# A mixture-of-experts kernel on one core: expert activations turned by VectorE block transposes, rows loaded whole and turned by TensorE

### What does this kernel compute?

```python
x  = inputs                                  # 4 x 512 x 512, float32
xn = layernorm(x)
out = x + attention(xn) + experts(xn)        # attention: conv, 16 heads, blocks of 128, output projection
# experts: H, F, E, K = 512, 800, 8, 2
top_vals, top_idx = top_k(softmax(xt @ gate_w.T), K); top_vals /= sum(top_vals)
act = silu(xt @ w1[e].T) * (xt @ w3[e].T)    # F = 800 columns
y   = sum over the chosen e of w_full[t, e] * (act @ w2[e].T)
```

### What was edited?

The `act` tile now has its columns in another order (the short chunk of 32 columns, kept three times, comes first), and the weights are packed to suit. VectorE transposes it with 16 instructions of 32 partitions by 7 x 32 elements, straight into an area of two adjoining PSUM banks; the DMA to `actr` and the seven TensorE transposes go. ScalarE makes the high part with one instruction instead of two, VectorE the low part with two instead of three. The rows of a tile are loaded by one plain DMA, and TensorE transposes them with four instructions between `up(n, 1)` and the down products; VectorE's transpose of them goes. The order of work on ScalarE and VectorE changes with that.

```diff
-        banks = [... psum_tensor(f"bank{i}", [P, 512], F32)) for i in range(8)]
+        banks = [... psum_tensor(f"bank{i}", [P, 512], F32)) for i in range(6)]
+        t["two_banks"] = ctx.enter_context(nc.psum_tensor("banks6_7", [P, 1024], F32))
+        banks += [t["two_banks"][:, 0:512], t["two_banks"][:, 512:1024]]
...
+            def transpose_rows(n):
+                pe.wait_ge(row_loaded, n * 16)
+                for c in range(DC):
+                    last = nc.tensor.transpose(xT[:, c * P:(c + 1) * P].bitcast(F32R), xrow[:, c * P:(c + 1) * P],
+                                               t["identr"][:])
+                last.then_inc(xT_done, 1)
...
-            def transpose_act(n):
-                pe.wait_ge(act_moved, n * 16)
-                for c in range(AC):
-                    ...
-                    last = nc.tensor.transpose(bank[0:cols.stop - cols.start, o:o + P].bitcast(F32R), actr[:, cols],
-                                               t["identr"][:])
-                last.then_inc(aT_done, 1)
...
                 up(n, 0, base, at)
-                if before:
-                    transpose_act(n)
                 up(n, 1, base, at)
+                if after:
+                    transpose_rows(n + 2)
                 if before:
                     down(n, *place(n - 1))
...
             def load_rows(n):
-                rows = xg_d[bass.ds(n * P, P), :].rearrange("(i b) (c j a) -> j b c i a", i=4, j=4, c=DC)
-                for j in range(4):
-                    a.dma_start(xrow[32 * j:32 * (j + 1), :].rearrange("b (c i a) -> b c i a", c=DC, i=4), rows[j])\
-                        .then_inc(row_loaded, 16)
+                a.dma_start(xrow[:].bitcast(F32), xg_d[bass.ds(n * P, P), :]).then_inc(row_loaded, 16)
...
             def hi_aT(n):
-                a.wait_ge(aT_done, n)
-                s.activation(aTh[:, 0:3, :], tA[:, 0:3 * P].rearrange("p (c t) -> p c t", c=3), ACT.Copy)
-                s.activation(aTh[:, 3:AC, :], tB[:].rearrange("p (c t) -> p c t", c=4), ACT.Copy).then_inc(aT_hi, 1)
+                a.wait_ge(act_turned, n)
+                if not isinstance(n, int) or n > 1:
+                    a.wait_ge(y_done, n - 1)
+                s.activation(aTh[:], aT[:], ACT.Copy).then_inc(aT_hi, 1)
...
-            def move_act(n):
-                a.wait_ge(actA, n + 1)
-                a.wait_ge(actB, n + 1)
-                a.dma_start(actr[:].bitcast(F32), act[:]).then_inc(act_moved, 16)
...
-            def turn_x(n):
-                ...
-                v.transpose(tX[:], xrow[:]).then_inc(x_turned, 1)
+            def turn_act(n):
+                d.wait_ge(actA, n + 1)
+                d.wait_ge(actB, n + 1)
+                if not isinstance(n, int) or n:
+                    d.wait_ge(aT_hi, n)
+                    d.wait_ge(aT_lo, n)
+                for i in range(4):
+                    for j in range(4):
+                        last = v.transpose(aT[32 * j:32 * (j + 1), :, 32 * i:32 * (i + 1)],
+                                           act[32 * i:32 * (i + 1), :].rearrange("p (c f) -> p c f", c=AC)
+                                           [:, :, 32 * j:32 * (j + 1)])
+                last.then_inc(act_turned, 1)
...
             def tile(n, before=True, after=True):      # VectorE
-                if after:
-                    turn_x(n + 2)
-                up_part(n, 0)
                 if before:
                     lo_aT(n)
-                up_part(n, 1)
+                up_part(n, 0)
                 if after:
                     lo_xT(n + 2)
+                up_part(n, 1)
+                turn_act(n)
```

More of the change, by code:

```diff
@@ L150, in build @@
         t["first_loaded"] = ctx.enter_context(nc.semaphore("first_loaded"))
-        banks = [ctx.enter_context(nc.psum_tensor(f"bank{i}", [P, 512], F32)) for i in range(8)]
+        banks = [ctx.enter_context(nc.psum_tensor(f"bank{i}", [P, 512], F32)) for i in range(6)]
+        t["two_banks"] = ctx.enter_context(nc.psum_tensor("banks6_7", [P, 1024], F32))
+        banks += [t["two_banks"][:, 0:512], t["two_banks"][:, 512:1024]]
         weights = (conv_w, columns, wq, wk, wv, bv, wo, proj_w, proj_b)
@@ L1042, in experts_block @@
         whi, wlo = sb("whi", [P, 2 * WCOLS], F32R), sb("wlo", [P, 2 * WCOLS], F32R)
-        xrow = sb("xrow", [P, DM])
+        xrow = sb("xrow", [P, DM], F32R)
         xTh, xTl = sb("xTh", [P, DC, P], F32R), sb("xTl", [P, DC, P], F32R)
-        act, actr = sb("act", [P, AC * P]), sb("actr", [P, AC * P], F32R)
+        act = sb("act", [P, AC * P])
+        aT = t["two_banks"][:, 0:AC * P].rearrange("p (c t) -> p c t", c=AC)
         aTh, aTl = sb("aTh", [P, AC, P], F32R), sb("aTl", [P, AC - 1, P], F32R)
         ysb = sb("ysb", [P, DM])
-        hA1, hA3, hB1, hB3, tA, tB, tX, yP = banks
+        hA1, hA3, hB1, hB3, xT, yP = banks[0:6]
         pool_turns, sp_turns = sem("pool_turns"), sem("sp_turns")
@@ L1055, in experts_block @@
         row_loaded = sem("row_loaded")
-        x_turned, xT_hi, xT_lo = sem("x_turned"), sem("xT_hi"), sem("xT_lo")
+        xT_done, xT_hi, xT_lo = sem("xT_done"), sem("xT_hi"), sem("xT_lo")
         hA_done, hB_done = sem("hA_done"), sem("hB_done")
         siluA, siluB, actA, actB = sem("siluA"), sem("siluB"), sem("actA"), sem("actB")
-        act_moved = sem("act_moved")
-        aT_done, aT_hi, aT_lo = sem("aT_done"), sem("aT_hi"), sem("aT_lo")
+        act_turned, aT_hi, aT_lo = sem("act_turned"), sem("aT_hi"), sem("aT_lo")
         y_done, y_copied, y_stored = sem("y_done"), sem("y_copied"), t["y_stored"]
@@ L1165, in _ @@
             mm = nc.tensor.matmul
+            def transpose_rows(n):
[4 more added lines that the diff above has]
+                last.then_inc(xT_done, 1)
             def up(n, part, base, at):
                 f = (FA, FB)[part]
+                if not isinstance(n, int) or n:
+                    pe.wait_ge((actA, actB)[part], n)
                 for w in range(2):
@@ L1177, in up @@
                 last.then_inc((hA_done, hB_done)[part], 1)
-            def transpose_act(n):
-                pe.wait_ge(act_moved, n * 16)
-                for c in range(AC):
-                    bank, o = (tA, c * P) if c < 3 else (tB, (c - 3) * P)
-                    cols = slice(c * P, (c + 1) * P) if c < AC - 1 else slice(FF, FF + 3 * FLAST)
-                    last = nc.tensor.transpose(bank[0:cols.stop - cols.start, o:o + P].bitcast(F32R), actr[:, cols],
-                                               t["identr"][:])
-                last.then_inc(aT_done, 1)
             def down(n, base, at):
@@ L1197, in down @@
                     w = bass.ds(at + (PIECE_AT[4] + c * DM), DM)
-                    three_passes(nc, yP[:, :], aTh[:, c, :], aTl[:, c, :], whi[:, w], wlo[:, w], c == 0, False)
-                last = mm(yP[:, :], aTh[0:3 * FLAST, AC - 1, :], whi[0:3 * FLAST, bass.ds(at + PIECE_AT[NPC - 1], DM)],
+                    three_passes(nc, yP[:, :], aTh[:, c + 1, :], aTl[:, c, :], whi[:, w], wlo[:, w], c == 0, False)
+                last = mm(yP[:, :], aTh[0:3 * FLAST, 0, :], whi[0:3 * FLAST, bass.ds(at + PIECE_AT[NPC - 1], DM)],
                           start=False, stop=True)
@@ L1206, in place, with tile @@
                 return base, at
-            def tile(n, before=True):
+            def tile(n, before=True, after=True):
                 base, at = place(n)
@@ L1213, in tile @@
                 up(n, 0, base, at)
-                if before:
-                    transpose_act(n)
                 up(n, 1, base, at)
+                if after:
+                    transpose_rows(n + 2)
                 if before:
                     down(n, *place(n - 1))
+            transpose_rows(1)
             tile(0, before=False)
             tile(1)
-            with pe.Fori(2, EXPERT_TILES) as n:
+            with pe.Fori(2, EXPERT_TILES - 1) as n:
                 tile(n)
-            transpose_act(EXPERT_TILES)
+            tile(EXPERT_TILES - 1, after=False)
             down(EXPERT_TILES, *place(EXPERT_TILES - 1))
@@ L1230, in load_rows, with hi_aT @@
             def load_rows(n):
-                rows = xg_d[bass.ds(n * P, P), :].rearrange("(i b) (c j a) -> j b c i a", i=4, j=4, c=DC)
-                if not isinstance(n, int) or n:
-                    a.wait_ge(x_turned, n)
-                for j in range(4):
-                    a.dma_start(xrow[32 * j:32 * (j + 1), :].rearrange("b (c i a) -> b c i a", c=DC, i=4), rows[j])\
-                        .then_inc(row_loaded, 16)
+                a.dma_start(xrow[:].bitcast(F32), xg_d[bass.ds(n * P, P), :]).then_inc(row_loaded, 16)
             def hi_xT(n):
-                a.wait_ge(x_turned, n)
+                a.wait_ge(xT_done, n)
+                s.activation(xTh[:], xT[:].rearrange("p (c t) -> p c t", c=DC), ACT.Copy).then_inc(xT_hi, 1)
+            def hi_aT(n):
+                a.wait_ge(act_turned, n)
                 if not isinstance(n, int) or n > 1:
```

(51 more changed lines are left out.)

### Where does the old version spend its time?

One profiled execution on the slowest core, in us unless ns is written; L12 is line 12 of the kernel. 1 busy time (PEld: TensorE's weight loads), 2 busy tenths in 40 slices (PEclk: granted clock), 3 DMA queues, 4 the chain that ended last, 5 costly groups with the idle time before them and its releaser, 6 DMA issues. The chain is left out here.

```text
span 990.7 us, 18041 instructions
## 1 busy us (share of the span) xinstructions
PE 909.2 (92%) x5436; PEld 790.9 (80%) x5437; DVE 440.9 (45%) x779; ACT 325.0 (33%) x905; POOL 488.8 (49%) x347
## 2 busy tenths in 40 slices
PE   3699898598999999999999999999979899999777
PEld 2478676588989999999998999999967787777565
DVE  6834973621232222322222223222218854974893
ACT  4325661521222212222122222222225534561573
POOL 2504770290660840937509375540005774776675
PEclk9899999799999999999999999999989999999979
DMA  9203546454462662556625556342214115113311
GB/s 341 102 25 120 210 182 255 110 179 141 120 206 76 180 183 68 184 150 180 183 58 176 169 165 193 93 127 79 69 66 146 33 56 189 42 42 119 94 44 64
DMA packets 124191, 129.23 MB, mean 130 GB/s; under 512 B 87232, under 2 KB 92352, under 8 KB 124160
## 3 DMA queue, kind: packets, MB, share of 16 engines
q1 hardware_dynamic: 22128, 64.52, 18.9%
q10 hardware_dynamic: 94752, 40.45, 15.1%
q0 software_dynamic: 7280, 23.86, 7.3%
HBM read 81.03 MB, written 29.88 MB: 112 GB/s over the span
## 5 line engine op out<-in xcount | busy, mean ns | idle before, releaser
L86 PE MATMUL bank<-whi,xTh 128*128 x624 | 219.3, 351 | 14.8 <-DVE xTl L1330 14.8
L88 PE MATMUL bank<-whi,xTl 128*128 x624 | 216.0, 346 | 0.0
L87 PE MATMUL bank<-wlo,xTh 128*128 x624 | 215.3, 345 | 0.0
L1080 POOL CAST whi<-shared 128x1536 fp32r<-128x1536 f32 (+2 forms) x49 | 67.4, 1376 | 233.0 <-PE bank L1199 182.5
L1087 POOL TENSOR_TENSOR wlo<-shared,whi 128x1536 fp32r<-128x1536 f32 (+1 forms) x42 | 151.0, 3595 | 3.4
L1255 ACT ACTIVATE act<-bank 128x384 f32<-128x384 f32 x78 | 39.3, 504 | 286.7 <-PE bank L88 251.9
L86 PEld LDWEIGHTS bank<-whi,xTh 128*128 128x128 f32 x624 | 118.5, 190 | 18.0 <-issue 16.0
L87 PEld LDWEIGHTS bank<-wlo,xTh 128*128 128x128 f32 x624 | 118.7, 190 | 2.2
L88 PEld LDWEIGHTS bank<-whi,xTl 128*128 128x128 f32 x624 | 118.2, 189 | 0.7
L1324 DVE STREAM_TRANSPOSE bank<-xrow 128x512 f32<-128x512 f32 x39 | 28.3, 727 | 164.2 <-DMA xrow<-dispatched_rows 164.2
L86 PE MATMUL bank<-whi,aTh 128*128 x234 | 92.4, 395 | 2.8 <-DVE aTh L1340 2.8
(11 more groups left out here) (244 smaller groups left out, 1679.2 us busy)
## 6 DMA issues: line engine op xcount, KB each, us to landing
shared<-in_experts SPq DMA_DIRECT2D x28, 768.0 KB, 4.7
actr<-act ACTq DMA_DIRECT2D x39, 448.0 KB, 3.2
shared<-in_experts SPq DMA_DIRECT2D x14, 832.0 KB, 4.6
xrow<-dispatched_rows ACTq DMA_DIRECT2D x156, 64.0 KB, 2.6
expert_rows<-ysb ACTq DMA_DIRECT2D x39, 256.0 KB, 2.1
xb<-in_x SPq DMA_DIRECT2D x4, 1024.0 KB, 8.6
first_raw<-in_experts SPq DMA_DIRECT2D x4, 768.0 KB, 8.5
res<-in_x SPq DMA_DIRECT2D x12, 256.0 KB, 5.0
```

Of the source, the lines that this page charges most:

```text
L86: nc.tensor.matmul(out, hi, rhi, start=first, stop=False)
L87: nc.tensor.matmul(out, hi, rlo, start=False, stop=False)
L88: return nc.tensor.matmul(out, lo, rhi, start=False, stop=last)
L1080: return eng.activation(dst, src, ACT.Copy) if eng is nc.scalar else eng.tensor_copy(dst, src)
```

### What were the times without the change?

| what | value |
|---|---|
| median of three runs | 983.7 us |
| profiled execution, its own time | 992.26 us |
| span of the profiled execution | 990.7 us |
| mean granted TensorE clock | 0.973 of full speed |
| busy: TensorE / VectorE / ScalarE / GpSimd | 909.2 / 440.9 / 325.0 / 488.8 us |
| from 300 to 700 us: TensorE busy per 100 us | 99.87, 99.36, 98.64, 100.00 us |
| from 300 to 700 us: VectorE busy per 100 us | 28.35, 29.00, 27.75, 28.33 us |
| VectorE, one tile, its instructions (mean) | 2 of 550 ns, and 683, 557, 547, 289, 254 and 727 ns |
| last tile: `act` last written at 723.09 + 0.55 us; transposes at 726.83 us; down products from 730.43 us | |
| DMA `actr<-act` | 39 of 448 KB, median 3.2 us from issue to landing |
| DMA `xrow<-dispatched_rows` | 156 of 64 KB, median 2.6 us |

### What was predicted before the run?

TensorE was taken to bound the experts block, 98.6 to 100 per cent busy. Terms: -8.7 (TensorE work) - 5.5 (copy waits) - 2 (start) + 2.6 (last tile) = about -13.5 us, so 970 us, range 963 to 979 us.

### What happened to the run time?

The edit saved 1.5% of the run time.

| kernel | runs | median | lowest to highest |
|---|---|---|---|
| before | 4 | 983.75 us | 983.6 to 985.38 |
| after | 4 | 969.05 us | 967.66 to 970.68 |

The ratio after to before is 0.9847 (95% interval 0.9829 to 0.9866), a gain of 14.7 us between the medians. The profiled execution of after took 967.66 us, its span is 966.1 us. That of before (992.26 us) lay some 8 us above the median of before, so the two spans (990.7 and 966.1 us) differ by more than the two medians do.

What follows compares the result with a forecast made beforehand.

Steps and rivals of the forecast that it cites:

- TensorE work: Experts block, each tile: four row transposes replace seven, saving 0.23 us a tile, 8.7 us for 38 tiles.
- VectorE: Experts loop: sixteen transposes of about 0.42 us, 6.7 us, plus 3.4 us make 10 us a tile, inside 13.5.
- The feared case: Experts loop: 32-partition transposes cost 727 ns, VectorE limits at 15 us a tile, about 1035 us; chance of slower 0.13.
- Waits for the copy of the activations: Experts loop: of TensorE's 6.8 us waiting for the activations' copy, about 5.5 us should go.
- "The DMAs that go cost nothing on the path": Experts block: removing DMAs was claimed to gain nothing on the path, so no term was counted for them.
- The start of the block: Start and second tile: of 14.8 us waiting for the rows' low part, 2 us goes without VectorE's 0.73 us transpose.
- The last tile: End of experts block: exposed chain starts down products about 11 us after up products instead of 8.3, 2.6 us later.

### Why the prediction came out as it did

The forecast was 970 us with 963 to 979, and the time 969.05 us. The main cause is TensorE work in a loop where TensorE is the limit: a steady tile went from 13.70 to 13.45 us, 9.7 us over the loop, in two traces of each kernel, and moved with each change in the number of transposes: 13.08 us with none, 13.45 us with four, 13.70 us with seven, 14.06 us with eleven. The other 5 us are three smaller terms (shorter waits, an earlier start, a longer last tile), and some were mis-sized.

- TensorE work, taken as 0.23 us a tile and 8.7 us in all: right, 0.25 us and 9.7 us.
- VectorE, taken as 0.42 us for each of the sixteen transposes and hidden behind TensorE: right, 423 ns each, and TensorE is 100% busy from 300 to 700 us. The feared case, 0.73 us each, which would have made VectorE the limit at about 1035 us, did not come. A transpose of 512 elements a partition took 727 ns, so 288 elements fewer saved 304 ns, about 1.06 ns each, as the forecast had it; the two also differ in partitions (128 and 32), which was not tried apart. The Trainium skill ("VectorE: DVE Perf Modes", Rules for kernel authors) advises TensorE for a 128x128 transpose when the result may go to PSUM. Where TensorE is the limit this case shows the opposite: with the activations and the rows both turned on VectorE (the rows with the help of four rearranging loads) the kernel took 958.61 us, with the rows on TensorE 967.94 to 969.05 us.
- Waits for the copy of the activations, taken as 5.5 us off: about right for a typical run, but read from a trace that was not typical, and from idle time alone. The idle time was 6.8 us there, but the tiles that waited were 10.2 us too long together: after the longest wait, 2.66 us, the granted clock was 0.50 for 2.8 us, which cost 1.4 us, and even a wait of 1.53 us with the clock at 1.00 made its tile 1.78 us longer. A second trace of the same kernel had 3.1 us of idle time and tiles 4.7 us too long. With the copy alone taken out the kernel took 980.91 us beside 986.59 us, a ratio of 0.9963 that says 3.7 us (1.2 to 6.2), where the medians differ by 5.7 us.
- "The DMAs that go cost nothing on the path": for the row loads this step failed. With only the four rearranging row loads replaced by one plain load, and TensorE's work left alone, the kernel took 978.41 us beside 986.59 us, a ratio of 0.9919 (0.9884 to 0.9954). ScalarE spent about 0.6 us on issuing each of the four, and they stood ahead of the copy in its queue: the copy was issued 2.0 us after its data was ready (224.08 against 222.03 us), and only 5.0 us before TensorE needed it. That is why a slow landing (up to 7.8 us) made TensorE wait. With the plain load the copy was issued 7.0 us ahead of its use and landed no sooner (median 3.1 us, at most 7.5 us), and TensorE waited 0.4 us for it in all. This speaks for the issue time, and not for the small packets of the four loads, though the packets were not tried apart. The 8 us are no further term of the change: they are the waits for the copy and the start of the block, seen from the side of the row loads. The Trainium skill ("DMA: Bandwidth & Descriptors", Issuing engines are not separate DMA queues) says that the time a sequencer needs to initiate a DMA is usually small relative to the DMA. Here four issues took 2.8 us, the loads themselves a median of 2.6 us. Its rule to issue a DMA early and to wait on its semaphore late (the same page, Rules for kernel authors) agrees with what the plain row load showed: 7.0 us instead of 5.0 us from the issue to the use.
- The start of the block, taken as 2 us off for a VectorE transpose of 0.73 us that leaves the chain: too small. The first down products ended 4.0 and 3.0 us earlier in two pairs of traces, one of each kernel. From the first row load to the first up product it took 10.16 us before and 6.39 us after, 3.8 us less. Of that 2.4 us is issue time, since the plain row load alone gave it (7.74 us), and the other 1.4 us came with the transposes on TensorE. Before, ScalarE's first split of the weights began 2.9 us after the first row load was issued; after, 0.47 us. The timelines of the start, first of the kernel before, then of the kernel after:

```profile
170.65 2.83 ACTq L1235 DMA_DIRECT2D xrow<-dispatched_rows  x4
173.53 2.86 ACT L1080 ACTIVATE whi<-first_raw 128x1536 fp32r<-128x1536 f32 x2 [5.55 <-issue]
...
180.81 0.68 PE L86 MATMUL bank<-whi,xTh 128*128 x1 [11.66 <-DVE xTl L1330]
```

```profile
170.91 0.41 ACTq L1234 DMA_DIRECT2D xrow<-dispatched_rows  x1
...
171.38 2.86 ACT L1082 ACTIVATE whi<-first_raw 128x1536 fp32r<-128x1536 f32 x2 [3.13 <-PEq L652]
...
177.30 0.68 PE L86 MATMUL bank<-whi,xTh 128*128 x1 [1.89 <-DVE xTl L1311]
```

- The last tile, taken as 2.6 us more: right. Its down products start 7.0 us after the last ones of the tile before, instead of 4.1 us, 2.9 us more, because the chain of 16 transposes, high part and low part is in the open. Timeline of after:

```profile
702.36 0.39 PE L1201 MATMUL bank<-whi,aTh 96*128 x1
...
706.80 0.92 ACT L1244 ACTIVATE aTh<-banks 128x896 fp32r<-128x896 f32 x1 [3.41 <-DVE banks L1321]
707.75 0.96 DVE L1328 TENSOR_TENSOR aTl<-banks,aTh 128x768 fp32r<-128x768 f32 x1 [0.98 <-ACT aTh L1244]
...
709.40 0.79 PE L86 MATMUL bank<-whi,aTh 128*128 x1 [6.64 <-DVE aTh L1330]
```

The whole tile, though, became 1.4 us longer in one pair of traces and 4.3 us in the other, since the granted clock after its wait was 0.50 for a length that differed: 2.7 us in this trace, and before the change 5.7 us in one trace and none in the other, though both had waited 2.8 us.

Set together: -9.7 (loop) - 3.5 (start, middle of two pairs) - 4.7 (tiles that waited for the copy, the second trace) + 2.8 (last tile, middle of two pairs) = -15.1 us, beside -14.7 us between the medians and -13.5 us in the forecast. That these agree so well is in part luck: with the 10.2 us of the first trace in place of 4.7 the sum would be -20.6 us, and the start, forecast 1.5 us too small, is partly offset by the waits, forecast 0.8 us too large. The rest of the span changed by 1 to 2 us in the pairs, and it differs by as much between kernels that have it in common, so nothing is claimed for it.

Open: how far the kernel before is slower in a typical run than its first four runs say (983.75 us there, 986.59 and 987.35 us in larger groups; beside the group with 986.59 us the kernel after took 967.94 us, a gain of 18.7 us between the medians), and what makes the spread that is left when the copy is gone (977.09 to 983.16 us).

### What carries over to other kernels?

When TensorE is 100% busy in the loop, count its instructions first: a transpose of 128 columns cost 0.09 us each time, whatever it was for, and belongs on an engine with room; here putting the activations on VectorE alone was worth more (958.61 us) than doing that and giving TensorE the rows. A DMA that is off the path still takes time of its issuing engine (0.35 us for a plain row load here, 2.8 us for the four that rearrange), and what stands behind it in that queue starts late: look at the time from the data being ready to the issue, and from the issue to the use. Take a term that rests on waits from more than one trace.

### What did the runs show of the hardware?

- Issuing a rearranging 64 KB row load took ScalarE's queue a median of 0.59 us, four in a row 2.65 to 2.83 us at the start of the block, a plain 256 KB row load 0.33 to 0.41 us; landing took a median of 2.6 and 2.7 us.
- A VectorE block transpose from SBUF to PSUM took 423 ns for 32 partitions by 224 elements and 727 ns for 128 partitions by 512.
- After TensorE had stood for 2.66 us its granted clock was 0.50 (1.2 GHz) for 2.8 us, with matmuls 0.35 us apart instead of 0.17. After 2.8 us of waiting ahead of the last down products the granted clock was 0.50 for 5.7 us in one execution (14 slow matmuls) and 1.00 throughout in another of the same kernel.
- A wait of 1.53 us with the granted clock at 1.00 made its tile 1.78 us longer.
